# Decoder layer on one core: the shared feed-forward's first products moved ahead of the queries' transposes

## What was changed

On TensorE the eight matmuls of the shared feed-forward's first products (into PC, from x2T and the weights s12) go ahead of the four transposes of the queries; they stood behind the first scores. On ScalarE the tanh and the biased copy that read these products go ahead of the exponential of the first scores. On VectorE the gate product z1, which stood behind the subtraction of the third features' maximum, goes ahead of the maximum of the first scores. The second product of the gate, z, stays where it is. Nothing is added or removed.

```diff
--- before.py
+++ after.py
@@ -642,6 +642,12 @@
                 elif Bb:
                     D_.prep_tensor(pe, 3)
                     D_.prep_tensor(pe, 4)
+                if Cc:
+                    after(pe, x2T_out, 1, c, 1)
+                    for r in range(2):
+                        last = project(PC[:, r * T:(r + 1) * T], lambda d: w["s12"][:, d, r * FH:(r + 1) * FH],
+                                       lambda d: x2T[:, :, d, :], DC)
+                    last.then_inc(h_mm, 1)
                 if Bb:
                     after(pe, rope_s, 1, b, 1)
                     for t in range(TT):
@@ -653,12 +659,6 @@
                     kv(a, 0)
                 if Bb:
                     scores(b, 0)
-                if Cc:
-                    after(pe, x2T_out, 1, c, 1)
-                    for r in range(2):
-                        last = project(PC[:, r * T:(r + 1) * T], lambda d: w["s12"][:, d, r * FH:(r + 1) * FH],
-                                       lambda d: x2T[:, :, d, :], DC)
-                    last.then_inc(h_mm, 1)
                 values_in_step_1(5, 6)
                 if A:
                     kv(a, 1)
@@ -807,17 +807,16 @@
                     f_exponent(a, 1)
                 elif Bb:
                     D_.prep_scalar(act, 3)
-                if Bb:
-                    s_exponent(b, 0)
-                values_in_step_1(5, 6)
-                if Cc:
-
+                if Cc:
                     after(act, h_mm, 1, c, 1)
                     after(act, z_s, 1, c - 1, 1)
                     if isinstance(c, int) and c == 0:
                         act.wait_ge(pre_pool, 6)
                     nc.scalar.activation(th[:], PC[:, 0:T], ACT.Tanh, bias=hb1[:], scale=0.5).then_inc(h_act, 1)
                     nc.scalar.activation(h2[:], PC[:, T:2 * T], ACT.Identity, bias=cols[:, SB2:SB2 + 1]).then_inc(h_act, 1)
+                if Bb:
+                    s_exponent(b, 0)
+                values_in_step_1(5, 6)
                 if A:
                     f_exponent(a, 2)
                 if Bb:
@@ -1033,6 +1032,10 @@
                     tt(qT[:].rearrange("p c t -> p (c t)"), PB[:], rbqT[:].rearrange("p c t -> p (c t)"), ALU.add).then_inc(qT_out, 1)
                 if A:
                     f_maximum(a, 2)
+                if Cc:
+                    after(dve, h_act, 2, c, 2)
+                    after(dve, z_s, 1, c - 1, 1)
+                    stt(out=z1[:], in0=PC[:, 0:T], scalar=cols[:, SB1:SB1 + 1], in1=h2[:], op0=ALU.add, op1=ALU.mult).then_inc(z1_s, 1)
                 if Bb:
                     s_maximum(b, 0)
                     s_subtract(b, 0)
@@ -1040,10 +1043,6 @@
                     f_subtract(a, 2)
                 if first:
                     pre_keys(3)
-                if Cc:
-                    after(dve, h_act, 2, c, 2)
-                    after(dve, z_s, 1, c - 1, 1)
-                    stt(out=z1[:], in0=PC[:, 0:T], scalar=cols[:, SB1:SB1 + 1], in1=h2[:], op0=ALU.add, op1=ALU.mult).then_inc(z1_s, 1)
                 if Bb:
                     s_maximum(b, 1)
                     s_subtract(b, 1)
```

## The computation

```python
# cross-attention
q = apply_rope(proj(query, Wq, bq), q_cos, q_sin)
k = apply_rope(proj(key, Wk, bk), k_cos, k_sin)
scores = jnp.einsum('bhqd,bhkd->bhqk', q, k) * scale
attn = jax.nn.softmax(scores, axis=-1)
out = jnp.einsum('bhqk,bhkd->bhqd', attn, v)
...
# shared feed-forward
x1 = jnp.einsum('btd,hd->bth', x, sw1) + sb1
x2 = jnp.einsum('btd,hd->bth', x, sw2) + sb2
sh = _ln(jax.nn.silu(x1) * x2, s_ln_g, s_ln_b)
shared_out = jnp.einsum('bth,dh->btd', sh, sw3) + sb3
...
x = _layernorm(x + attn(x)); x = _layernorm(x + xattn(x, ctx, ctx)); x = _layernorm(x + ffn(x))
```

## The kernel as it stood

| what | value |
|---|---|
| time, median of 3 runs | 501.96 us (499.34 to 505.02) |
| profiled execution: its own time, its span | 503.08 us, 501.3 us |
| TensorE busy | 436.4 us (87%) |
| VectorE busy | 327.9 us (65%) |
| ScalarE busy | 168.8 us (34%) |
| in the steady step from 201 to 244 us (43 us): TensorE, VectorE, ScalarE busy | 40.33, 31.34, 18.25 us, granted clock 1.00 |
| in that step, the copy x2T out of PSUM on ScalarE | starts at 203.12 us, takes 0.58 us |

### Profiler output for the unedited kernel

One profiled execution on the slowest core, in us unless ns is written; L12 is line 12 of the kernel. 1 busy time (PEld: TensorE's weight loads), 2 busy tenths in 40 slices (PEclk: granted clock), 3 DMA queues, 4 the chain that ended last, 5 costly groups with the idle time before them and its releaser, 6 DMA issues.

```text
span 501.3 us, 7939 instructions
## 1 busy us (share of the span) xinstructions
PE 436.4 (87%) x2594; PEld 339.0 (68%) x2594; DVE 327.9 (65%) x720; ACT 168.8 (34%) x248; POOL 112.4 (22%) x169
## 2 busy tenths in 40 slices
PE   5798979998998899889999988998978684799980
PEld 3676857986786688678778866976765362465650
DVE  0976387288758857875886687588665342276783
ACT  2132245425524531643544255334502321023210
POOL 2034010031023012201402030140143004414234
PEclk9988999999999999999999999999989887599986
DMA  8901010002012010101010120110010011311100
GB/s 293 321 1 44 6 42 1 2 6 65 14 34 67 2 42 5 64 0 43 13 55 21 25 65 0 42 27 0 21 26 23 1 43 47 97 56 32 42 0 22
DMA packets 26592, 21.45 MB, mean 43 GB/s; under 512 B 13442, under 2 KB 22154, under 8 KB 26443
## 3 DMA queue, kind: packets, MB, share of 16 engines
q1 hardware_dynamic: 25272, 18.36, 12.0%
q0 software_dynamic: 576, 1.31, 1.1%
q10 hardware_dynamic: 722, 1.52, 0.9%
HBM read 13.99 MB, written 6.82 MB: 42 GB/s over the span
## 4 chain that ended last, share of the span: by engine, by line
PE 40%; issue 10%; DVE 10%; ACT 6%; POOL 2%; DMA 1%; DVEq 0%; ACTq 0%; POOLq 0%
PE psum_a L366 9%; PE psum_features L366 5%; PE psum_b L366 5%; PE psum_c L366 4%; PE psum_features L1494 3%; DVE smax L888 2%; PE psum_scores L366 2%; PE psum_probs_t L527 2%; PE psum_scores L1494 2%; ACT phi L742 2%; ACT phi L745 2%; DVE pr L893 1%; DVE fmax L866 1%; PE psum_a L1520 1%; PE psum_b L1520 1%
## 5 line engine op out<-in xcount | busy, mean ns | idle before, releaser
L749 ACT ACTIVATE pr<-pr 128x616 f32<-128x616 f32 x32 | 22.9, 717 | 66.6 <-DVE pr L893 66.6
L366 PEld LDWEIGHTS psum_b<-vbd,prT 128*128 128x128 f32 x320 | 38.4, 191 | 9.2 <-ACT prT L723 5.7
L366 PE MATMUL psum_b<-vbd,prT 128*128 128x68 f32 (+1 forms) x320 | 41.0, 276 | 1.4 <-ACT prT L723 1.2
L888 DVE TENSOR_REDUCE smax<-psum_scores 128x8 f32<-128x616 f32 x32 | 25.6, 799 | 25.6 <-PE psum_scores L366 25.6
L866 DVE TENSOR_REDUCE fmax<-psum_features 128x16 f32<-128x1024 f32 x32 | 39.1, 1222 | 3.7 <-PE psum_features L366 3.4
L366 PE MATMUL psum_features<-projbd,qk 64*128 64x256 f32 x256 | 36.7, 406 | 4.5 <-DVE phi L879 3.0
L1112 POOL TENSOR_SCALAR rs<-mv 128x2 f32<-128x2 f32 x24 | 4.6, 193 | 158.2 <-issue 134.0
L879 DVE TENSOR_TENSOR phi<-psum_features,shift 128x1024 f32<-128x1024 f32 x32 | 39.2, 1224 | 1.1
L742 ACT ACTIVATE phi<-phi 128x1024 f32<-128x1024 f32 x32 | 33.7, 1053 | 14.2 <-DVE phi L879 14.0
L366 PE MATMUL psum_features<-xT,weights 128*128 128x256 f32 x128 | 33.3, 409 | 5.7 <-DMA weights<-in_w_aq 5.7
L366 PEld LDWEIGHTS psum_a<-va,phi 128*128 128x128 f32 x256 | 31.7, 191 | 8.5 <-issue 7.9
(11 more groups left out here) (210 smaller groups left out, 823.3 us busy)
## 6 DMA issues: line engine op xcount, KB each, us to landing
xT<-in_xT SPq DMA_DIRECT2D x8, 256.0 KB, 2.7
xrow<-in_x SPq DMA_DIRECT2D x8, 256.0 KB, 3.0
w<-in_w_units SPq DMA_DIRECT2D x8, 256.0 KB, 2.6
x_rows<-x SPq DMA_DIRECT2D x8, 256.0 KB, 2.9
y_rows<-y SPq DMA_DIRECT2D x8, 256.0 KB, 2.1
out<-x SPq DMA_DIRECT2D x8, 256.0 KB, 2.1
w_units<-in_w_units SPq DMA_DIRECT2D x1, 1024.0 KB
cst<-in_cst ACTq DMA_DIRECT2D x1, 845.0 KB, 7.9
```

Of the source, the lines that this page charges most:

```text
L366: return nc.tensor.matmul(o, l, r, start=start, stop=stop)
L749: nc.scalar.activation(pr[:, u, 0:HALF], pr[:, u, 0:HALF], ACT.Exp, scale=SCALE).then_inc(s_exp, 1)
L888: nc.vector.tensor_reduce(smax[:, u, :].rearrange("p (s j) -> p s j", s=2), banks(PS[:]), AX_X, ALU.max).then_inc(s_max, 1)
```

## Expected

A steady step was taken to hang on the pass from TensorE to VectorE to ScalarE, with TensorE bounding behind it. Six steps of +1.0 us plus 1.5 us for the seventh made 502.0 + 7.5 = 509.5 us, range 503.5 to 513.5.

## Measured

The edit cost 2.6% of the run time.

The changed kernel took 517.18 us (median of 4 runs, 512.95 to 523.99) beside 502.89 us of the kernel before; the ratio is 1.0263, 95% interval 1.0162 to 1.0365, so about 13 us slower. The ratio compares fast runs with fast runs and so leaves out the profiled execution, which took 523.99 us (span 522.2 us) and is the longest of the four. Its mean granted clock is also the lowest: 0.899, against 0.933, 0.924 and 0.918 in the runs of 512.95, 516.09 and 518.27 us.

What follows compares the result with a forecast made beforehand.

Steps and rivals of the forecast that it cites:

- slower by over 1%: Whole kernel: the outcome given chance 0.68, beside 0.23 for within 1% and 0.09 for faster by over 1%.
- VectorE's chain sets the plain delay: Steady step: VectorE, nearly without gaps, carries the chain over score maxima and subtractions from 211.99 to 219.08 us.
- the other way: Later steps bound by TensorE throughout: filling the 0.85 us gap in seven steps saves up to 6 us, 496 us; given little.
- +1.0 us of plain delay a step: Maximum of the first scores in each of six steady steps: starts at 208.9 instead of 207.94 us.
- 1.15 us for the later transposes: TensorE: products run from 203.86 to about 205.85 us, so the queries' transposes start some 1.15 us later than 204.71.
- 0.72 us of idle time that VectorE no longer has: VectorE no longer idles 0.72 us for the first scores, which is subtracted from the delay.
- 0.54 us for the gate product: VectorE, ahead of the first scores' maximum: gate product of 0.48 us and about 0.06 to start.
- TensorE waits longer there at no price: Probabilities' transposes: TensorE reaches them earlier and waits there longer; no cost was entered for this.
- 1 to 2 us in the seventh step: Seventh step, where less work covers the latency: 1 to 2 us more, entered as 1.5 us.

## Looking back

### Why the prediction had the sign right and the size wrong

The prediction was 509.5 us, range 503.5 to 513.5, slower by over 1% with a chance of 0.68. The kernel took 517.18 us, ratio 1.0263 (1.0162 to 1.0365). A steady step below is one in which all three batches of the pipeline are at work; its time is the distance between two copies of x2T out of PSUM.

**The main cause** is TensorE's clock. The new order takes the 2 us of feed-forward products away from between the first scores and the first transposes of the probabilities, where they covered the pass through VectorE (maximum, subtraction) and ScalarE (exponential). TensorE then idles 1.98 us in one piece there, and its clock fell from 2.4 to 1.2 GHz in the last 0.6 us of that wait or within 1.5 us behind it, in six of six steady steps of the profiled execution and in four of six of a second one. With four unused matmuls laid into the wait, and all else of the change kept, the clock stayed full behind that place in all six steady steps and the kernel took 504.44 us, ratio 1.0076 (1.0032 to 1.012). The seven steps that hold the change took 329.3 and 325.4 us in the two profiles of the changed kernel, 308.8 us with the wait filled and 306.0 us before the change. Of the 2.6 to 3.0% that the change cost, some 0.8% is thus the order itself, and the larger part, 9 to 11 us, came with the wait and the clock behind it.

**Right: the sign, and that VectorE's chain sets the plain delay.** The transposes of the queries start later behind the products, and the queries' sum, the features' maximum and the score maximum follow. Steps at full clock were 0.44 us longer (45.34 against 44.90 us). The gain of up to 6 us that the prediction named as the other way did not come, though the 0.85 us idle gap was filled. Which of the two ways it would be was closer than the prediction had it, since it looked at VectorE's chain only from the second score maximum on. Ahead of that the chain lay on TensorE, the moved products included, and the two ended together: the exponential at 210.43 us, and TensorE's work ahead of the transposes that need it at 210.49 us.

```profile
209.46 1.03 PE L366 MATMUL psum_a<-va,phi 128*128 128x96 f32 x8
...
209.71 0.72 ACT L749 ACTIVATE pr<-pr 128x616 f32<-128x616 f32 x1 [3.98 <-DVE pr L893]
```

So TensorE's head start of 2 us was worth nothing, and all of the later exponential's 0.44 us went into the step.

**Luck: slower by over 1%.** This came true only by the clock, which is no part of the prediction. With the wait filled the kernel is some 0.8% slower (interval 0.3 to 1.2%), so by the plain delay it would most likely have stayed within 1%.

**Wrong in size: +1.0 us of plain delay a step; 0.44 us was measured.** The sum was 1.15 us for the later transposes, less 0.72 us of idle time that VectorE no longer has, plus 0.54 us for the gate product. The queries' sum came 0.85 us later and not 1.15: counted from the copy of x2T, the products began 0.07 us sooner than the idle gap of 0.85 us had begun, the rows of adjacent groups overlap by 0.16 us (the products start at 207.35 and last 1.99 us, and the transposes start at 209.18), and the transposes took 0.60 us in place of 0.66. The gate product ahead of the score maximum cost 0.31 us and not 0.54, as it starts 0.08 to 0.09 us before the maximum ahead of it ends, and the next maximum starts 0.39 us behind it, before its 0.47 us are over. 0.85 - 0.72 + 0.31 = 0.44. With the gate product alone put back in its old place, a step at full clock took 45.05 us, 0.29 us less, which bears out the 0.31. In a queue without gaps the start-to-start distance was the cost of an instruction here, and its duration too much.

**The step that failed: that TensorE waits longer there at no price.** The prediction said that TensorE reaches the probabilities' transposes earlier and waits longer, and gave this no cost. It cost 9 to 11 us of the whole. The wait was free for the chain but not for the clock: at 0.5 the fourth features took 2.08 us instead of 1.13 us, the third part of the key-value products 2.02 us instead of 1.13 us, and these are on the way to the next maxima on VectorE. A steady step with the clock fallen took 46.9 to 48.4 us against 45.34 us at full clock. The 48.3 and 48.4 us are of the sixth, which has a second low stretch late in it.

**Wrong: 1 to 2 us in the seventh step.** In the interval of that step the plain order costs 0.12 us (37.22 against 37.10 us, with the wait filled). In the changed kernel it cost 6.02 us in the first profile and 6.01 us in the second (43.12 and 43.11 us), with a mean clock of 0.72 over 30 us in place of 0.93 over 26 us; its wait for the first exponential was 2.49 us in place of 0.56 us. Of the seven steps this one, with the least work for TensorE, lost most.

**Is it the wait, or the place of the products?** The old order was kept and VectorE alone was held up by four unused products, so that TensorE waited 1.96 to 1.99 us in five steady steps and 1.82 us in the first: the clock fell behind the wait in three of six, and the kernel took 525.68 us, ratio 1.0517 (1.0438 to 1.0596), where plain delay of 1.96 us in seven steps gives about 515. With three such products the wait was mostly 1.23 us, the clock did not fall behind it in any steady step, and the kernel took 511.29 us. So a wait of this length brings the low clock in either order, in some steps or in all. The Trainium skill, TensorE: Matmul & The Clock Gate, section "HAM oscillation — how this bites in real kernels", describes this for a kernel that waits for DMA, some 3 to 5 us, between bursts of matmuls: the clock drops in each wait and each next burst begins cold. The traces here agree in that TensorE works at a granted clock of 0.50 behind a wait, here for ScalarE's exponential. They differ in that a wait of 1.98 us was enough, and in that the clock did not drop in each.

**What stays open.** Equal waits of 1.96 to 1.98 us in the same kernel were followed by a low clock in some steps and not in others; what decides is not shown. Nor was it tried how far the shorter idle gaps ahead of a wait count: in the old order, with gaps of 0.85 and 0.51 us around the queries' transposes, the clock fell once behind these alone, in the kernel with three unused products on VectorE. The time of the changed kernel varied with the clock: 512.95 to 518.27 us with mean clocks from 0.933 down to 0.918.

### What to carry to other kernels

Before work of TensorE is moved forward to fill a short idle gap, ask what it covered where it stood: here 2 us of matmuls covered the way of the scores through two other engines, and two gaps of 0.85 and 0.51 us were traded for one of 1.98 us. Read the granted clock behind the longest wait, not only the sum of the idle time; here a wait of TensorE, which was not the bottleneck at that place, put the chain on TensorE by halving its clock. Independent work of TensorE was worth most in the longest wait of the step, as four unused matmuls laid there showed. It has to fit: seven of them lasted longer than the wait and took the kernel to 512.75 us in place of 504.44 us.

### What the runs showed of the hardware that was not expected

- Added work made the changed kernel faster: 8 more instructions of TensorE in each of seven steps (1.92 us, in a wait of 1.98 us), and the ratio fell from 1.0263 to 1.0076.
- The clock fell after waits much shorter than the low stretch that followed: 1.98 us idle, then some 3.4 or 6.8 us at 0.5 in the steady steps, and twice it fell while TensorE still waited. Behind waits of mostly 1.70 us it fell in two of six steady steps, behind waits of mostly 1.23 us in none of five.
- A float32 matmul stands as two instructions of TensorE in the trace: seven of 128x256 were 14 instructions of 3.21 us. A transpose is one instruction. So the moved products, eight instructions in the rows, are four matmuls and not eight.
